# Node order from counts, slot tiles gathered as unshifted runs, and attention products in shorter pieces

### What is the reference?

```python
h = (x @ W).reshape(N, H, C)                      # N 6250, H 4, C 32
e = leaky_relu(alpha_s[src] + alpha_d[dst], 0.2)
e_exp = exp(e - segment_max(e, dst)[dst])
alpha = e_exp / (segment_sum(e_exp, dst)[dst] + EPS)
out = segment_sum(h[src] * alpha[:, :, None], dst) + bias
...
x = layernorm(x + gat(gat_elu(x)))
x = layernorm(x + residual_layer(x, src, dst, edge_weight))
x = layernorm(x + attention_layer(x, edge_index))
x = layernorm(x + edge_mlp_layer(x, src, dst))
```

### Which lines change?

Node order: each node's first edge is now found by counting. Two engines count, for each of 50 columns of node numbers, how many of 806 sampled destinations (every 256th) are smaller; a gather fetches the 256 destinations around, and these are counted too. The rank comes from one-hot passes over the degree, and a permutation on TensorE replaces the scatter. Slot building: source and weight lie as pairs, so one gather starts at the node's very edge and brings a run of 64 pairs, with no shifting; the seven tiles of a band have a buffer each; GpSimd gathers the band's input rows after its seven slot gathers. Where the dense weights are built alongside, the five VectorE products of a unit are cut from seven tiles into pieces of three, three and one. Some waits are written out in place of a helper, with the same instructions.

```diff
+        batches = [(0, 8), (8, 12), (20, 12), (32, 12), (44, TN - 44)]
...
+                act.activation(junk_a[:, i % 2, :], firsts[:, :], ACT.Sign, bias=less[:, t:t + 1],
+                               accum_out=signs[:, t:t + 1]).then_inc(signed, 1)
...
+            for b, (at, n) in enumerate(batches):
+                pool.wait_ge(rows_ready, b + 1)
+                for t in range(at, at + n):
+                    pool.indirect_dma_start(runs[:, t, :], None, dst_rows,
+                                            bass.IndirectOffsetOnAxis(row_i[:, t:t + 1], 0)).then_inc(run_in[b], 16)
...
+                mm = pe.matmul(placed[:, :, :].rearrange("p v t -> p (v t)"), hot[:, t, :],
+                               spread[:, t, :, :].rearrange("p v t -> p (v t)"), start=(t == 0), stop=(t == T - 1))
...
-            with dve.Fori(0, HSTEPS // 2) as i:
-                for u in range(2):
-                    take(dve, free[u])
-                    lo = low[:, ds((2 * i + u) * HK, HK)].unsqueeze(2).broadcast_to([P, HK, P])
-                    hi = high[:, ds((2 * i + u) * HK, HK)].unsqueeze(2).broadcast_to([P, HK, T])
-                    c(dve.tensor_tensor(hot_low[:, u], lo, ramp[:, :].unsqueeze(1).broadcast_to([P, HK, P]),
-                                        ALU.is_equal))
-                    c(dve.tensor_tensor(hot_high[:, u], hi, ramp[:, 0:T].unsqueeze(1).broadcast_to([P, HK, T]),
-                                        ALU.is_equal))
-                    dve.sem_inc(hot[u], 1)
...
+            for at, n in batches:
...
+                for t in range(at, mid):
...
+                    c.go(dve.tensor_scalar(junk[:, t % 2, :], firsts[:, :], nid[:, t:t + 1], 0.0, ALU.is_lt, ALU.add,
+                                           accum_out=cnt[:, t:t + 1]))
...
+                c(dve.tensor_scalar(row_f[:, at:at + n], cnt[:, at:at + n], -1.0, 0.0, ALU.add, ALU.max))
+                c(dve.tensor_copy(row_i[:, at:at + n], row_f[:, at:at + n]))
+                dve.sem_inc(rows_ready, 1)
...
+            for b, (at, n) in enumerate(batches):
+                dve.wait_ge(run_in[b], 16 * n)
+                for t in range(at, at + n):
...
+                    c.go(dve.tensor_scalar(junk[:, t % 2, 0:DCOLS], runs[:, t, :], nid[:, t:t + 1], 0.0, ALU.is_lt, ALU.add,
+                                           accum_out=within[:, t:t + 1]))
...
+            c(dve.scalar_tensor_tensor(first[:, :], row_f[:, :], float(DCOLS), within[:, :], ALU.mult, ALU.add))
...
+            c(dve.tensor_tensor(pay[:, :, 1], first[:, 1:TN], first[:, 0:T], ALU.subtract))
+            c(dve.tensor_scalar(key[:, :], pay[:, :, 1], float(P - 2), 1.0, ALU.min, ALU.add))
...
+            c(dve.tensor_tensor(hot[:, :, :], key[:, :].unsqueeze(2).broadcast_to(wide),
+                                k.ramp[:, :].unsqueeze(1).broadcast_to(wide), ALU.is_equal))
+            c(dve.tensor_reduce(count[:, :], hot[:, :, :].rearrange("p t b -> p b t"), AX.X, ALU.add))
...
+            c(dve.tensor_tensor(same[:, :, :], key[:, :].unsqueeze(2).broadcast_to([P, T, T]),
+                                key[:, :].unsqueeze(1).broadcast_to([P, T, T]), ALU.is_equal))
...
+            c(dve.tensor_reduce(mine[:, :], same[:, :, :], AX.X, ALU.add))
...
+            c(dve.tensor_tensor(prod[:, :, :], hot[:, :, :], base[:, :].unsqueeze(1).broadcast_to(wide), ALU.mult))
+            c(dve.tensor_reduce(rank[:, :], prod[:, :, :], AX.X, ALU.add))
+            c(dve.tensor_tensor(rank[:, :], rank[:, :], mine[:, :], ALU.add))
...
+            for g in range(NB):
+                grp = slice(g * B7, (g + 1) * B7)
+                c.go(dve.tensor_tensor(hot[:, grp, :], low[:, grp].unsqueeze(2).broadcast_to([P, B7, P]),
+                                       k.ramp[:, :].unsqueeze(1).broadcast_to([P, B7, P]), ALU.is_equal))
+                c(dve.tensor_tensor(same[:, grp, :], high[:, grp].unsqueeze(2).broadcast_to([P, B7, T]),
+                                    k.ramp[:, 0:T].unsqueeze(1).broadcast_to([P, B7, T]), ALU.is_equal))
+                for v in range(3):
+                    put = c.go(dve.tensor_tensor(spread[:, grp, v, :], same[:, grp, :],
+                                                 pay[:, grp, v:v + 1].broadcast_to([P, B7, T]), ALU.mult))
...
-def build_slots(k, edge_rows, slot_src, turned):
+def build_slots(k, edge_runs, slot_src, turned, x_dram, x):
...
+            for b in range(NB):
+                with pool.Fori(0, band_chunks(pool, b)):
+                    pool.wait_ge(rids_ready, 1)
+                    pool.sem_clear(rids_ready)
+                    for w in range(B7):
+                        pool.indirect_dma_start(raw[:, w, :], None, edge_runs,
+                                                bass.IndirectOffsetOnAxis(rid[:, w:w + 1], 1)).then_inc(rows_in[w], 16)
+                for t in range(b * B7, (b + 1) * B7):
+                    pool.indirect_dma_start(x[:, t, :], None, x_dram,
+                                            bass.IndirectOffsetOnAxis(k.nodec[:, t:t + 1], 0)).then_inc(x_in, 16)
+            pool.wait_ge(x_in, 16 * T)
...
+            def tile(w):
+                hold(rows_in[w], got.value())
+                run = raw[:, w, :].rearrange("p (c v) -> p v c", v=2)
+                ok = valid[:, w % 2, :]
+                c(dve.tensor_scalar(ok, k.ramp[:, 0:CH], left[:, w:w + 1], None, ALU.is_lt))
+                dve.wait_ge(half_free, 1)
+                dve.sem_inc(half_free, -1)
                 for q in range(2):
                     part = slice(q * CH, (q + 1) * CH)
-                    c.go(dve.tensor_copy(half[part, 1, part], work[part, 1, 0:CH].bitcast(F32)))
-                c(dve.scalar_tensor_tensor(valid[:, :], work[:, 0, 0:CH], float(-DUMMY), valid[:, :],
-                                           ALU.add, ALU.mult))
-                c.go(dve.tensor_scalar(outs[:, :, ds(w, 1)], valid[:, :].unsqueeze(2), float(DUMMY), None, ALU.add))
+                    c.go(dve.tensor_copy(half[part, w, 1, part], run[part, 1, :].bitcast(F32)))
+                c(dve.scalar_tensor_tensor(ok, run[:, 0, :], float(-DUMMY), ok, ALU.add, ALU.mult))
+                c.go(dve.tensor_scalar(outs[:, :, w:w + 1], ok.unsqueeze(2), float(DUMMY), None, ALU.add))
                 for q in range(2):
                     part = slice(q * CH, (q + 1) * CH)
-                    last_half = c.go(dve.tensor_scalar(half[part, 0, part], valid[part, :], float(DUMMY), None,
-                                                       ALU.add))
-                c.until(last_half)
-                c.reset()
+                    c.go(dve.tensor_scalar(half[part, w, 0, part], ok[part, :], float(DUMMY), None, ALU.add))
...
                 dve.sem_inc(halved, 1)
...
+                    mine = ds(b * B7, B7)
+                    c.go(dve.tensor_copy(left[:, :], lefts[:, mine]))
+                    c(dve.tensor_scalar(at[:, :], starts[:, mine], float(E), None, ALU.min))
+                    c(dve.tensor_copy(rid[:, :], at[:, :]))
+                    dve.sem_inc(rids_ready, 1)
+                    c.go(dve.tensor_scalar(lefts[:, mine], lefts[:, mine], float(CH), None, ALU.add))
+                    c(dve.tensor_scalar(starts[:, mine], starts[:, mine], float(-CH), None, ALU.add))
+                    got.advance(16)
+                    dve.wait_ge(written, 1)
+                    dve.sem_clear(written)
+                    for w in range(B7):
+                        tile(w)
...
+        step = 3 if beside is not None else B7
...
                 for half, dst in ((0, first), (1, second)):
-                    part = slice(half * B7, (half + 1) * B7)
-                    ins = dve.tensor_tensor(by_head(dst[:, :, :]), by_head(got[:, part, 0:VB]),
-                                            weight[:, part, :].unsqueeze(3).broadcast_to([P, B7, heads, dim + 1]),
-                                            ALU.mult)
+                    for at, n in split(B7, step):
+                        part = slice(half * B7 + at, half * B7 + at + n)
+                        ins = dve.tensor_tensor(by_head(dst[:, at:at + n, :]), by_head(got[:, part, 0:VB]),
+                                                weight[:, part, :].unsqueeze(3).broadcast_to(
+                                                    [P, n, heads, dim + 1]), ALU.mult)
                 ins.then_inc(ga.used, 1)
-                c(dve.tensor_tensor(by_head(acc[:, :, :]), by_head(acc[:, :, :]),
-                                    share.unsqueeze(3).broadcast_to([P, B7, heads, dim + 1]), ALU.mult))
-                c(dve.tensor_tensor(second[:, :, :], first[:, :, :], second[:, :, :], ALU.add))
-                dve.tensor_tensor(acc[:, :, :], acc[:, :, :], second[:, :, :], ALU.add)
+                for at, n in split(B7, step):
+                    part = slice(at, at + n)
+                    scaled = c.go(dve.tensor_tensor(by_head(acc[:, part, :]), by_head(acc[:, part, :]),
```

(241 more changed lines are left out.)

192 lines of the change are left out of this document (48 added, 144 removed).

### What did one profiled run look like?

How to read it: one execution, slowest core, us unless ns; L and a number is a source line. 1 busy time by engine, 2 the same in 40 slices (tenths; PEclk the granted TensorE clock), 3 DMA queues, 4 the chain that set the end, 5 groups by cost and what they waited for, 6 DMA issues and landing times. The chain is left out here.

```text
span 13923.9 us, 96648 instructions
## 1 busy us (share of the span) xinstructions
PE 3653.1 (26%) x15751; PEld 2442.2 (18%) x15850; DVE 7013.8 (50%) x11171; ACT 2577.8 (19%) x6544; POOL 7848.3 (56%) x7838
## 2 busy tenths in 40 slices
PE   2011112223321222322692100000042111111787
PEld 1011111222210122222341100000021111111343
DVE  8673445556544555555203556666552222222777
ACT  0410222333311222332000000000000000000686
POOL 0114767777757677775001677777605677777013
PEclk9998555666655556665895555555575555555899
DMA  0001464444525444444570374444402633334776
GB/s 2 10 26 41 82 77 95 95 96 106 100 59 69 86 96 96 101 101 84 186 260 28 96 104 112 112 112 112 103 3 92 92 106 108 106 105 102 225 259 219
DMA packets 840656, 1414.45 MB, mean 102 GB/s; under 512 B 191956, under 2 KB 623802, under 8 KB 827672
## 3 DMA queue, kind: packets, MB, share of 16 engines
q0 software_dynamic: 277856, 659.70, 23.7%
q10 hardware_dynamic: 448192, 336.76, 9.6%
q1 hardware_dynamic: 114552, 417.44, 8.7%
HBM read 1058.01 MB, written 355.29 MB: 102 GB/s over the span
## 5 line engine op out<-in xcount | busy, mean ns | idle before, releaser
L851 POOL DMA_INDIRECT ring<-gat_table,index x3640 | 3856.0, 1059 | 1227.3 <-issue 1043.4
L851 POOL DMA_INDIRECT ring<-b_table,index x1820 | 1730.5, 951 | 670.2 <-issue 516.8
L851 POOL DMA_INDIRECT ring<-kv_table,index x1820 | 1721.9, 946 | 591.8 <-issue 526.2
L982 PE MATMUL pairs<-hot_lo,hot_hi 128*128 128x128 f32 x6272 | 945.4, 324 | 1402.2 <-ACT hot_lo L1012 1401.4
L1012 ACT ACTIVATE hot_lo<-hot_lo,wt 128x128 f32<-128x128 f32 x3136 | 928.5, 387 | 1337.2 <-remote 1171.1
L982 PEld LDWEIGHTS pairs<-hot_lo,hot_hi 128*128 128x128 f32 x6272 | 919.9, 238 | 1455.6 <-issue 1454.0
L1649 DVE TENSOR_TENSOR tb<-bt,att 128x1792 f32 x130 | 263.1, 2024 | 1664.3 <-DVEq L107 1664.3
L976 PE MATMUL pairs<-nil 128*128 128x512 bf16 x686 | 342.3, 598 | 2374.2 <-ACT dstage L1021 2328.4
L1131 ACT ACTIVATE p<-x 128x56 f32<-128x56 f32 (+1 forms) x390 | 98.3, 252 | 4591.5 <-DVE x L1075 4591.5
L1671 PE MATMUL bt<-ident,ring 128*128 128x128 f32 x1820 | 417.8, 422 | 1932.2 <-PEq L107 1932.2
L1082 DVE TENSOR_TENSOR first<-ring,p 128x924 f32<-128x924 f32 (+1 forms) x390 | 441.8, 1133 | 850.8 <-DVEq L107 836.1
(11 more groups left out here) (373 smaller groups left out, 8914.9 us busy)
## 6 DMA issues: line engine op xcount, KB each, us to landing
kept_ring<-kept SPq DMA_DIRECT2D x260, 896.0 KB, 4.6
dense_weights<-dstage ACTq DMA_DIRECT2D x196, 1024.0 KB
mat<-dense_weights SPq DMA_DIRECT2D x98, 1568.0 KB, 6.2
kept<-tb ACTq DMA_DIRECT2D x132, 896.0 KB
ring<-gat_table,index POOLq DMA_INDIRECT x3640
ring<-kv_table,index POOLq DMA_INDIRECT x1820
ring<-b_table,index POOLq DMA_INDIRECT x1820
index<-slot_src SPq DMA_DIRECT2D x536, 4.8 KB
```

Of the source, the lines that this page charges most:

```text
L851: pool.indirect_dma_start(self.ring[:, r * UG + i, :], None, self.table, bass.IndirectOffsetOnAxis(self.index[:, half, at:at + 1], 0)).the ...
L982: mm = pe.matmul(self.ps[:, b, i * P:(i + 1) * P], self.hot_hi[:, 4 * b + i, :], self.hot_lo[:, 4 * b + i, :], start=False, stop=False, sk ...
```

### How fast was the old version?

| | before |
|---|---|
| profiled execution, its own time | 13925.74 us |
| span of its trace | 13923.9 us |
| PE busy | 3653.1 us (26%) |
| DVE (VectorE) busy | 7013.8 us (50%) |
| ACT (ScalarE) busy | 2577.8 us (19%) |
| POOL (GpSimd) busy | 7848.3 us (56%) |
| issue of the first slot gather | 710.18 us |
| issue of the last input gather | 1195.71 us |

### Faster or slower?

New time over old: 0.9205, so faster.

The changed kernel takes 12814.51 us (median of 4 runs, 12812.41 to 12820.52) against 13921.59 us before in the same comparison: ratio 0.9205, 95% interval 0.9189 to 0.9221. That is 1,107 us less.

The account below looks back on a forecast made before the run. A serial chain was taken to bound the start, GpSimd's 3,640 row gathers the graph attention layers. 13,922 less 860 (node order, slots) and 290 (products) gives 12,772 us; predicted 12,770 us, range 12,620 to 12,930.

Parts of the forecast that it names:

- forecast of 185 us for the new order: Before the first slot gather: counts, gathers, wide passes and a sort replace histogram and scatter, 185 us against 710 us.
- the sort and its tail: At the end of the new node order: sorting and the remaining work take about 60 us.
- 336 us forecast: In slot building: seven short operations per tile, 1.8 us instead of 8; stage about 150 us instead of 486 us.
- input gathers hide between the tiles: In slot building: input gathers fit between slot tiles, a band taking 18 to 21 us.
- The products: In the two graph attention layers: shorter VectorE products free GpSimd's held gathers, saving 290 us.
- the added VectorE time hidden: In the graph attention layers: VectorE time added by shorter pieces costs nothing, because GpSimd is the bound.
- about 70% of the 411 us of excess: In the graph attention layers: pieces of 396 elements free this share of 0.113 x 3,640 gathers' excess, 290 us.
- one-hot operations of 512 elements: In the graph attention layers: beside these 695 ns operations gathers take 0.94 to 1.06 us, hardly held.
- The sum: Whole kernel: 860 us from node order and slots plus 290 us from products, 13,922 down to 12,772 us.
- The slower outcome that was named: In the graph attention layers: shorter products hold more gathers, 990 us more, about 14,050 us; chance of slower 0.02.

### Why was the prediction right, and where a term was off?

**The main cause is the serial work ahead of the first convolution, which shrank by 889 us of the 1,113.5 us between the two traces (1,107 us between the medians).** Node order is the larger part: the first slot gather leaves at 162 us instead of 710 us. With the old node order put back alone it left at 703 us again, and the kernel took 13,414 us (one run) where the changed one would take about 12,847 us on that chip. The one-hot histogram (to 416 us), the ranks (to 617 us) and the scatter (to 679 us), one after the other, gave way to 50 counts, 50 gathers and a few wide passes. The forecast of 185 us for the new order was 23 us too high, mostly in one term: the sort and its tail, put at 60 us, took 41 us (121 to 162 us).

**Slot building: 347 us saved, 336 us forecast.** A tile fell from 8.1 us (the median) to 2.9 us. The forecast that input gathers hide between the tiles held: GpSimd issues seven of them in each band of 20.4 us, while VectorE works on tiles. That the shift steps go is only part of it: with one slot gather in flight in place of seven the stage took 286 us, against 139 us with seven and 486 us before.

**The products: right in kind, mis-sized in one term.** The forecast took GpSimd's gathers to be the limit of the convolutions, held beside the long VectorE products, with the added VectorE time hidden. This was shown: with the products alone made whole again (seven tiles in one instruction) the mean gather went from 998 back to 1,057 ns and the kernel lost some 197 us, and with the shorter products GpSimd's idle time stayed at some 1,230 us. But the forecast freed about 70% of the 411 us of excess, the time that these gathers take beyond those of the multi-head layer: 290 us; the trace has 223 us, 54%. Held gathers became shorter rather than few: before, 555 gathers took over 1.1 us, on average 0.74 us longer than the usual 944 ns; after, 369 did, by 0.37 us. In both kernels a held gather ends some 0.82 us after the VectorE operation that it met, so a shorter piece shortens each hold, but a gather that meets one is still held. The forecast also took the one-hot operations of 512 elements, which build the dense weights, to hold hardly any; 55 of the 555 were held by them, with 25 us of the excess. The length of a piece is not the whole rule: beside pieces of 132 elements back to back single gathers took 3.8 us, and the kernel with such pieces took 13,221 us.

The Trainium skill says in "SBUF — State Buffer", section "SBUF: two separate sides", that a VectorE instruction with two SBUF inputs and a GpSimd instruction that reads SBUF exclude each other for the whole of an instruction. The trace agrees where products are long: gathers are held by up to 0.95 us beside products of 1.13 us with both inputs in SBUF, and stay at 945 ns in the multi-head layer, whose weights lie in PSUM. Beside pieces of 132 elements back to back the measurement goes further: a hold outlasts fourteen instructions.

**The sum.** 860 us were forecast for node order and slot building together and 895 us came (889 us at the first gather of the convolutions); 290 us were forecast for the products and 221 us came. The two misses partly cancel, which is luck, so 12,814.5 us lies only 45 us above the forecast of 12,770 us, inside its range. The slower outcome that was named, shorter pieces that hold gathers more, did not happen with pieces of three tiles, but did with pieces of one.

### What carries over to other kernels?

Look first for a serial prologue: a stage in which one engine at a time works is read from the starts of its first and last instructions, and regrouping it can be worth more than tuning the layers behind it. Where gathers issued by GpSimd are the limit, compare their mean time between stages; what they take more beside VectorE products from SBUF is time to win, but the best piece length has to be measured, since both whole products and very short pieces were worse here. A wait that lets another engine in costs the waiting engine time, and can bring the two into step.

### What had not been expected of the hardware

Seven VectorE pieces of 132 elements took 1.53 us where a whole product of 924 took 1.13 us, and a gather that fell among them took up to 3.8 us. A wait after each such piece brought the mean gather from 1,112 to 974 ns, yet a wait after each piece of 396 raised it from 998 to 1,051 ns. Why a gather gets in between back-to-back pieces of 396 elements but not of 132 was not settled. A reduction that reads its input at a stride of 128 elements took 10.6 us for 6,272 elements, against 6.7 us for one that reads along the row.
